# Attention output kept turned and scaled by separately taken sums, in two phases of an eleven-phase transformer kernel

### What is the reference?

```python
def _self_attn(h, w_qkv, b_qkv, w_so, b_so):            # the shifted phase: WIN 64, SHIFT 32
    qkv = jnp.roll(h @ w_qkv + b_qkv, -SHIFT, axis=1)
    ...                                                 # two windows of 64 tokens, 16 heads
    attn = jax.nn.softmax(scores, axis=-1)
    o = jnp.einsum('bnhqk,bnkhd->bnqhd', attn, v).reshape(B, L, C)
    return jnp.roll(o, SHIFT, axis=1) @ w_so + b_so

def _topk_cross_attn(h, ctx, w_q, b_q, w_kv, b_kv, w_co, b_co):   # the search phase: TOPK 16 of 77 keys
    ...
    top_s, top_i = jax.lax.top_k(scores, TOPK)
    attn = jax.nn.softmax(top_s, axis=-1)
    ...
    return o @ w_co + b_co                              # the result is gated and added to x
```

### What was edited?

In the shifted (window) and the search (top) phase all four chunks are multiplied into the turned output. The sums come from the exponentials: in the shifted phase VectorE sums chunks 1 to 3 and GpSimd chunk 0 by halving; in the search phase GpSimd shifts the 16 found scores, ScalarE exponentiates them, and GpSimd sums them. The inverse sums are widened to 128 columns, transposed, copied, and multiplied with the turned output into ONT. The shifted phase's channels are ordered by a permutation of the weights made on the host. In the other three kinds of attention the last value products are 32 instead of 128 columns wide. Several small products, products of zeros and PSUM copies move from one engine or place to another.

```diff
             def values(p, c, start=False, stop=False, j0=0, j1=CH):
...
             def last_values(p, half):
-                kind, n, c = PHASES[p], nk(PHASES[p]), NCH - 1
...
-                    for j in (2 * half, 2 * half + 1):
-                        at = (c * (CH + 1) + 2 + j) * VALS
-                        ins = pe.matmul(bank(last_bank(p), P * j, P * j + P), PT[0:n, c, j, :], flat[:, at - P:at],
-                                        start=True, stop=True)
+                n, c = nk(PHASES[p]), NCH - 1
+                for j in (2 * half, 2 * half + 1):
+                    ins = pe.matmul(bank(2, VALS * j, VALS * j + VALS), PT[0:n, c, j, :],
+                                    values_of(p)[0:n, c, 1 + j, :], start=True, stop=True)
...
+            def turn_over(p):
+                pe.wait_ge(over_wide_ready.sem, over_wide_ready.count(p))
+                pe.transpose(bank(over_bank(p), 0, P), over_wide[:, :], ident).then_inc(overT_done.sem, 1)
...
-            def project_out(p, more_cols=False):
-                l, name = LAYER[p], out_weight(p)
+            def project_out(p):
                 pe.wait_ge(on_ready.sem, on_ready.count(p, 2))
-                pe.transpose(bank(BQ, 0, P), ON[:, :], from_window if PHASES[p] == WINDOW else ident).then_inc(
-                    onT_done.sem, 1)
-                if more_cols:
-                    cols(1, "ada", 2, 4, 3)
+                pe.transpose(bank(BQ, 0, P), ON[:, :], ident).then_inc(onT_done.sem, 1)
+                if p == 0:
+                    pe.wait_ge(loaded["w0"], 16)
+                    pe.wait_ge(loaded["context"], 16)
+                    kv_products(0, 1).then_inc(made["kv0_made"], 1)
+                elif p == 1:
+                    cols(1, "ada", 1, 3, 3)
                 else:
                     idle(2, BXT)
+                add_output(p)
+
+            def add_output(p):
                 pe.wait_ge(onT_ready.sem, onT_ready.count(p))
...
@@ turned_attention (self, cross, rope) @@
+                elif p == 1:
+                    out_products(0, "co", BXT, 0).then_inc(made["co0_made"], 1)
...
-                if p == 0:
-                    pe.wait_ge(loaded["w0"], 16)
-                    pe.wait_ge(loaded["context"], 16)
-                    kv_products(0, 1).then_inc(made["kv0_made"], 1)
-                    out_products(0, "co", 3, 256).then_inc(made["co0_made"], 1)
-                    cols(0, "ada_ff", 0, 2, 3, 400).then_inc(made["cols0_made"], 1)
-                elif p == 1:
+                if p == 1:
                     pe.wait_ge(loaded["w1"], 16)
-                    cols(1, "ada", 0, 2, 3)
-                else:
+                    cols(1, "ada", 0, 1, 3)
+                elif p:
                     idle(3, BXT)
...
@@ weights_for @@
                 if p == 1:
+                    cols(0, "ada_ff", 0, 2, 3, 400).then_inc(made["cols0_made"], 1)
                     pe.wait_ge(gates_ready[0], 2)
                     m2_products(0, 0, BQ)
                     m2_products(0, 2, BSET).then_inc(made["m2_0_made"], 1)
-                    idle(2, BXT)
                 if p == 2:
-                    cols(1, "ada", 4, 9, 3).then_inc(made["cols1_made"], 1)
-                    idle(1, BXT)
+                    cols(1, "ada", 3, 9, 3).then_inc(made["cols1_made"], 1)
...
@@ window_attention @@
                 pe.wait_ge(pt_ready[2].sem, pt_ready[2].count(p))
-                values(p, 2, stop=True)
+                values(p, 2)
                 pe.wait_ge(pt_last_ready[0].sem, pt_last_ready[0].count(p))
-                last_values(p, 0)
-                turn_output(p)
+                values(p, 3, j1=2)
+                turn_over(p)
                 pe.wait_ge(pt_last_ready[1].sem, pt_last_ready[1].count(p))
-                last_values(p, 1)
+                values(p, 3, stop=True, j0=2)
                 attention_biases(p)
-                idle(3, BXT)
-                project_out(p)
+                idle(1, BXT)
+                add_output(p)
...
@@ top_attention @@
                 project(p)
+                idle(2, BSET)
...
                 transposes(p, 1)
                 idle(4, 1)
-                pe.wait_ge(pt_ready[1].sem, pt_ready[1].count(p))
-                values(p, 1)
-                idle(3, 1)
+                idle(5, 1)
                 pe.wait_ge(kept["e2o_a_kept"], 1)
                 pe.wait_ge(sel_last.sem, sel_last.count(p, 1))
                 transposes(p, 2)
+                pe.wait_ge(pt_ready[1].sem, pt_ready[1].count(p))
+                values(p, 1)
                 pe.wait_ge(sel_last.sem, sel_last.count(p, 2))
                 last_transposes(p, 0)
-                pe.wait_ge(pt_ready[2].sem, pt_ready[2].count(p))
-                values(p, 2, stop=True)
                 pe.wait_ge(sel_last.sem, sel_last.count(p, 3))
                 last_transposes(p, 1)
+                turn_over(p)
+                pe.wait_ge(pt_ready[2].sem, pt_ready[2].count(p))
+                values(p, 2)
                 pe.wait_ge(pt_last_ready[0].sem, pt_last_ready[0].count(p))
-                last_values(p, 0)
-                turn_output(p)
+                values(p, 3, j1=2)
                 pe.wait_ge(pt_last_ready[1].sem, pt_last_ready[1].count(p))
-                last_values(p, 1)
+                values(p, 3, stop=True, j0=2)
                 attention_biases(p)
-                idle(3, BXT)
-                project_out(p)
+                add_output(p)
...
@@ VectorE @@
+            def sum_window(p, c):
+                dve.wait_ge(wexp_done.sem, wexp_done.count(p, c + 1))
+                dve.tensor_reduce(sums[:, :, c], E[:, c, 0:CH // 2, :].rearrange("p i (h k) -> p (i h) k", h=2), AX.X,
+                                  ALU.add).then_inc(window_sums.sem, 1)
+
+            def over_window(p):
+                dve.wait_ge(window_sums.sem, window_sums.count(p, NCH - 1))
+                dve.wait_ge(window_halved.sem, window_halved.count(p, 6))
+                dve.reciprocal(over_sums[:, :, :].rearrange("p j c -> p (j c)"),
+                               sums[:, :, :].rearrange("p j c -> p (j c)")).then_inc(over_ready.sem, 1)
+                dve.wait_ge(over_ready.sem, over_ready.count(p))
+                dst, src = over_columns()
+                dve.tensor_copy(dst, src).then_inc(over_wide_ready.sem, 1)
+
+            def normalise_turned(p):
+                dve.wait_ge(overT_ready.sem, overT_ready.count(p))
+                dve.wait_ge(pv_done.sem, pv_done.count(p))
+                src = out_bank(p)
+                if PHASES[p] == TOP:
+                    dve.tensor_tensor(ONT[:, 0:P], bank(src, 0, P), OVER[:, :], ALU.mult).then_inc(onT_ready.sem, 1)
+                    return
+                dve.tensor_tensor(ONT[:, 0:SHIFT], bank(src, P - SHIFT, P), OVER[:, P - SHIFT:], ALU.mult)
+                dve.tensor_tensor(ONT[:, SHIFT:], bank(src, 0, P), OVER[:, :], ALU.mult).then_inc(onT_ready.sem, 1)
...
@@ GpSimd, in the search phase @@
                     cols2()
+                    shift_top(p, 0)
                     select(p, 0)
                     select(p, 1)
+                    sum_top(p, 0)
+                    shift_top(p, 1)
+                    sum_top(p, 1)
+                    over_top(p)
                     gates(2)
...
+            def sum_top(p, pair):
+                c0, half = 2 * pair, half_t[:, pair, :, :, :]
+                pool.wait_ge(top_exp.sem, top_exp.count(p, pair + 1))
+                add_halves(p, top_halved, 4 * pair, half, top_e[:, c0:c0 + 2, :, :], 16)
+                add_halves(p, top_halved, 4 * pair + 1, half[..., 0:4], half, 8)
+                add_halves(p, top_halved, 4 * pair + 2, half[..., 0:2], half, 4)
+                add_halves(p, top_halved, 4 * pair + 3, sums[:, :, c0:c0 + 2].rearrange("p j c -> p c j").unsqueeze(3), half, 2)
+
+            def over_top(p):
+                pool.wait_ge(top_halved.sem, top_halved.count(p, 8))
+                pool.tensor_tensor(over_sums[:, :, :].rearrange("p j c -> p (j c)"),
+                                   sums[:, :, :].rearrange("p j c -> p (j c)"),
+                                   minus_one[:, :].broadcast_to([P, H]), ALU.pow).then_inc(over_ready.sem, 1)
+                pool.wait_ge(over_ready.sem, over_ready.count(p))
+                dst, src = over_columns()
+                pool.tensor_copy(dst, src).then_inc(over_wide_ready.sem, 1)
...
@@ ScalarE, in the search phase @@
                     keep_e2o_a()
                     copy_pt(p, 0)
                     keep_e2o_b()
+                    exps_of_top(p, 0)
                     top_exps(p, 2)
+                    top_exps(p, 3)
+                    exps_of_top(p, 1)
                     copy_pt(p, 1)
-                    top_exps(p, 3)
-                    copy_pt(p, 2)
+                    preload(ACT.Silu, p)
                     copy_last_pt(p, 0)
-                    copy_last_pt(p, 1)
+                    copy_over(p)
```

(112 more changed lines are left out.)

56 lines of the change are left out of this document (27 added, 29 removed).

### What did one profiled run look like?

The page is one execution under the profiler, slowest core; times in us unless marked ns, Lnnn a source line. Parts: engine busy times, 40 slices in busy tenths (PEclk is TensorE's granted clock), DMA queues, the critical chain, the costliest instruction groups (busy, mean ns, idle before and its releaser), DMA issues.

```text
span 116.7 us, 2377 instructions; the slowest of 8 cores (113.0 to 116.7 us)
## 1 busy us (share of the span) xinstructions
PE 104.1 (89%) x899; PEld 76.9 (66%) x909; DVE 54.6 (47%) x248; ACT 59.5 (51%) x175; POOL 18.2 (16%) x44
## 2 busy tenths in 40 slices
PE   6979999899798889989999898969899899997980
PEld 2548886689684466569764666836785577786880
DVE  6536763442315742299973413425842173003372
ACT  5533603386357741353729563565533268357760
POOL 6700201000522000103950001011001000104000
PEclk9999999999999999996569999999999999999999
DMA  4799999991000000000000000000000000000000
GB/s 93 118 295 348 316 302 371 339 335 79 0 0 3 6 0 0 0 0 6 0 0 0 3 0 0 0 0 6 0 0 0 6 0 0 0 0 8 0 0 22
DMA packets 1883, 7.74 MB, mean 66 GB/s; under 512 B 464, under 2 KB 1232, under 8 KB 1488
## 3 DMA queue, kind: packets, MB, share of 16 engines
q1 hardware_dynamic: 1728, 7.53, 20.8%
q10 hardware_dynamic: 144, 0.07, 0.2%
HBM read 7.53 MB, written 0.07 MB: 65 GB/s over the span
## 4 chain that ended last, share of the span: by engine, by line
PE 67%; issue 12%; ACT 10%; DVE 4%; POOL 4%; ACTq 0%; POOLq 0%; DVEq 0%
PE PS L724 12%; PE PS L728 6%; PE PS L899 4%; PE PS L947 4%; POOL rstd L421 3%; PE PS L878 3%; PE PS L908 3%; PE PS L741 3%; PE PS L929 3%; PE PS L1156 3%; ACT HT L523 3%; PE PS L764 2%; PE PS L817 2%; DVE MX L1393 2%; ACT square L506 2%
## 5 line engine op out<-in xcount | busy, mean ns | idle before, releaser
L724 PE MATMUL PS<-zero_b 128*128 128x512 bf16 x70 | 22.7, 427 | 1.5 <-POOL zero_b L410 0.9
L421 POOL TENSOR_TENSOR rstd<-var_eps,minus_half 128x1 f32<-128x1 f32 x10 | 5.6, 558 | 69.6 <-ACT square L506 69.6
L1393 DVE TENSOR_REDUCE MX<-PS 128x4 f32<-128x512 f32 (+2 forms) x20 | 9.8, 544 | 7.9 <-PE PS L878 7.3
L724 PEld LDWEIGHTS PS<-zero_b 128*128 128x128 bf16 x80 | 8.6, 113 | 6.7 <-issue 3.7
L501 ACT ACT_TABLE_LOAD x8 | 10.3, 1283 | 0.1
L566 ACT ACTIVATE E<-PS,MX 128x128 f32<-128x128 f32 (+2 forms) x24 | 6.0, 342 | 7.5 <-DVE MX L1393 7.5
L899 PE MATMUL PS<-FIRST,MX 128*128 128x128 f32 (+1 forms) x48 | 6.9, 277 | 0.6 <-DVE MX L1393 0.5
L511 ACT ACTIVATE XN<-PS,rstd 128x128 f32<-128x128 f32 x9 | 3.3, 368 | 6.0 <-POOL rstd L421 6.0
L609 ACT ACTIVATE ONT<-PS 128x128 f32<-128x128 f32 x6 | 1.7, 278 | 9.2 <-PE PS L959 9.2
L908 PE MATMUL PS<-FIRST,E 128*77 128x128 f32 (+1 forms) x34 | 5.9, 290 | 0.4 <-ACT E L566 0.3
L899 PEld LDWEIGHTS PS<-FIRST,MX 128*128 128x128 f32 (+1 forms) x48 | 5.3, 141 | 1.5 <-DVE MX L1393 1.4
(11 more groups left out here) (277 smaller groups left out, 230.5 us busy)
## 6 DMA issues: line engine op xcount, KB each, us to landing
W<-in_w SPq DMA_DIRECT2D x1, 2052.5 KB, 22.7
W<-in_w SPq DMA_DIRECT2D x1, 1920.0 KB, 13.1
W<-in_w SPq DMA_DIRECT2D x1, 1600.0 KB, 17.6
W<-in_w SPq DMA_DIRECT2D x1, 768.0 KB, 6.9
W<-in_w SPq DMA_DIRECT2D x1, 320.0 KB, 5.9
W<-in_w SPq DMA_DIRECT2D x1, 192.0 KB, 4.9
W<-in_w SPq DMA_DIRECT2D x1, 128.0 KB, 3.3
TABLES<-in_tables SPq DMA_DIRECT2D x1, 128.0 KB, 13.0
```

The source lines that it names most:

```text
L421: pool.tensor_tensor(rstd[:, :], var_eps[:, :], minus_half[:, :], ALU.pow).then_inc(rstd_done.sem, 1)
L724: pe.matmul(bank(at, 0, 512), zero_b[:, :].broadcast_to([P, P]), zero_b[:, :].broadcast_to([P, 512]), start=True, stop=True)
L1393: dve.tensor_reduce(MX[:, c, :], bank(c, 0, CH * n).rearrange("p (h k) -> p h k", h=CH), AX.X, ALU.max, negate=True).then_inc(max_done.sem, 1)
```

### How fast was the old version?

| | |
|---|---|
| time, median of 3 runs | 118.54 us (118.45 to 118.57) |
| profiled execution: its time, its span | 118.46 us, 116.7 us (slowest core, core 0) |
| span of cores 0 to 7 | 116.7, 114.5, 116.3, 113.0, 115.3, 115.3, 115.2, 116.5 us |
| granted clock of cores 0 to 7, mean | 0.971, 1.000, 0.971, 1.000, 0.985, 0.984, 0.985, 0.971 |
| busy share of core 0 | TensorE 89%, its weight loads 66%, VectorE 47%, ScalarE 51%, GpSimd 16% |
| chain of waits, by engine | TensorE 67%, issue 12%, ScalarE 10%, VectorE 4%, GpSimd 4% |
| products of zeros (L724) | 70, 22.7 us busy |

### What did the forecast say?

At each attention's end, TensorE's queued work and the path through VectorE and ScalarE were taken to count. Savings of 1.0 (shifted), 1.2 (search), 1.2 (narrower products) and 0.6 (self) sum to 4.0 us: 114.5 us, range 112.5 to 116.6.

### Faster or slower?

Run time went down by 0.67%.

| | before | after |
|---|---|---|
| time, median of 4 runs each | 118.50 us (118.30 to 118.57) | 117.62 us (117.53 to 117.81) |
| ratio to before, with its 95% interval | | 0.9933 (0.9911 to 0.9955) |
| profiled execution: time, span of the slowest core | 118.46, 116.7 us | 117.55, 115.8 us |

A forecast was written before the change was run, and what follows sets the result against it.

The forecast's parts named there:

- the price of GpSimd's chain in the search phase: Search phase: GpSimd's small sums 0.2 to 0.4 us each, its chain ending near 66.4 us, the turned sums near 66.8.
- The predicted saving of 1.2 us: End of the search phase: the product into x lands near 67.9 us instead of 69.16, about 1.2 us saved.
- The clock: Granted clock on all cores: may add or take, which core falls can't be told, left at no gain.
- the ways to a slower kernel: Strongest: removed fillers idle TensorE, clock falls again for 3 us, GpSimd's chain doubles: 119.7 us; chance of slower 0.06.
- The shifted phase: Its end, from output copy to product into x, 2.67 us before: product near 44.95 instead of 46.00, about 1.0 us saved.
- The work moved out of the end of the self phase: First of the four phases: ON's transpose no longer waits behind the next phase's work, about 0.6 us saved.
- Narrower last products: Self, both cross and rope phases: a pair at 32 columns takes a third of 0.6 us, about 0.3 us saved each.
- The rope phase: One of the four phases with narrower last products: about 0.3 us saved.

### Why was the prediction wrong?

The direction was right and the size was not: 114.5 us was predicted, in a range from 112.5 to 116.6, and the kernel took 117.62 us against 118.50 before. Of the 3.1 us that are missing from the forecast 4.0 us, 1.07 are in the search phase (0.13 us saved where 1.2 were forecast) and 1.13 in the glu phase behind it, which had no term.

**The main cause.** In the search phase the change lets GpSimd raise 16 sums per partition to the power -1. That instruction takes 2.93 us. TensorE waits for its result ahead of everything that is left of the phase and stands for 2.98 us; on all eight cores of the profiled execution the granted clock then falls to 0.50 (1.2 GHz), on seven of them for about 6.8 us, within 62.4 to 71.2 us, and on one for 3.4 us, so that the rest of this phase and the beginning of the next one run slowly. With VectorE taking the reciprocal (0.24 us) and the widening copy behind it, and nothing else changed, the kernel took 113.25 us. With the power kept and 13 products of zeros put into TensorE's wait it took 115.40 us. So of the 4.4 us between 117.62 and 113.25, 2.2 us are the fall of the clock (117.62 to 115.40) and 2.15 us are the wait itself (115.40 to 113.25), which agrees with the wait's own length, 0.78 us in place of 2.98. With the old search phase put back the kernel took 114.30 us: as written, the search part of the change costs 3.3 us and eats most of what the rest brings.

The Trainium skill, page "TensorE: Matmul & The Clock Gate", section "What's actually happening", says that the throttled level is the default and that activity lifts it; by that rule a long standstill brings the clock down, and the runs agree, since filling the standstill with products of zeros kept it at 1.00. It is not without exception: over eight executions of two kernels with this standstill the clock stayed up on one core of 64.

**The step that failed: the price of GpSimd's chain in the search phase.** The prediction gave each of its small sums 0.2 to 0.4 us, and this held (0.21 to 0.32 us). But it let the whole chain end 1.0 us after VectorE's last selection (66.4 against 65.4 us) without a price for the power, which is no sum. In the changed kernel the sums are ready 0.1 us after the last selection (61.1 against 61.0 us) and the widened inverses 3.4 us after it (64.4 us), of which the power is 2.93. Rows of before bore on it and were not used for this. On GpSimd of core 0 an addition takes 0.20 us for nine elements per partition, and the power of -1/2 in every norm takes 0.57 us for one:

```profile
54.23 0.20 POOL L443 TENSOR_TENSOR AG<-cols_raw,FIRST 128x9 f32<-128x9 f32 x1 [6.68 <-ACT cols_raw L614]
70.13 0.57 POOL L421 TENSOR_TENSOR rstd<-var_eps,minus_half 128x1 f32<-128x1 f32 x1 [10.15 <-ACT square L506]
```

No row gave the power's price at 16 elements, but the warning was there. The predicted saving of 1.2 us would have been right in kind, not in size: with the reciprocal the search phase takes 19.6 us, against 20.36 us on cores of before with a steady clock, 0.76 us less.

**The clock: named, but in the wrong place.** The prediction left the clock at no gain and put its fall among the ways to a slower kernel, through removed products of zeros. Two things happened. The early fall, between 52 and 60 us on six cores of the profiled execution of before, is on no core of the profiled executions of the changed kernel and of its six variants. It had cost the slowest core 2.8 us (23.15 against 20.36 us in the search phase). And a new one came, through the standstill, which cost 2.2 us. The two nearly cancel.

Why the early fall went is open. The two products of zeros that the change put behind the projection are not the reason, as two kernels without them do not fall there either: one with VectorE's reciprocal (113.10 us) and one with the old search phase (114.30 us). The new ending of the search phase isn't the reason either, as the second of these has the old one. Two candidates are left. One is in the search phase itself: nine products that make the next layer's columns are 128 instead of 48 columns wide in the changed kernel and in every variant; on core 0 of the kernel before they run from 51.25 to 53.5 us, and the clock falls at 53.3. The other is what changed in the phases ahead of it, which also start the search phase about 2 us earlier. No run took these apart.

**What luck would have done.** With the reciprocal the change takes 113.25 us, which is inside the predicted range. That would not have made the prediction's account right. The terms that it named come to about 2.7 us of the forecast 4.0 (1.21 shifted, 0.76 search, 0.55 self, 0.18 cross, 0.09 second cross, less 0.13 in rope), and the early fall, which it had left at nothing, gives another 2.8. Together they are 5.4 us, by phases of single cores, beside the 5.25 us between 118.50 and 113.25.

**The shifted phase: right.** Forecast was a saving of 1.0 us; the phase went from 12.70 to 11.49 us, 1.2 us. VectorE's sums took 0.41 us each, as estimated (0.4).

**The work moved out of the end of the self phase: about right.** Forecast were 0.6 us for the earlier transpose beside 0.3 us for narrower products. The second norm starts 0.55 us earlier from slowest core to slowest core. This start differs by 1.5 us among the cores of before, so this number is a weak one; in the medians of the eight cores it went from 18.69 to 17.52 us, 1.17 us earlier.

**Narrower last products: right sign, wrong size.** Forecast were 0.3 us in each of four phases, 1.2 us in all, on the thought that a product of 32 columns takes a third of one of 128. A pair of them went from 0.61 to 0.53 us. With the wide form put back, each of the three later phases grew by 0.08 to 0.09 us and the kernel took 117.83 us. A product here also needs its stationary operand loaded, and the weight loads of such a pair take 0.52 us in both forms. That fits a floor set by the loads; no run changed the loads to show it. The Trainium skill, page "TensorE: Matmul & The Clock Gate", section "LDWEIGHTS (loading the stationary operand)", counts the time of a load by the columns of the stationary operand alone; by that rule narrowing the moving operand changes nothing of it, and the trace agrees.

**The rope phase.** Forecast were 0.3 us saved; it got 0.13 us longer (13.62 to 13.75 us) although the narrow products give 0.09 us there. Its only other difference is the order on TensorE: the maxima of chunk 2 are now subtracted ahead of the transposes of chunk 0. VectorE's first copy of the transposed weights, counted from the start of the phase's norm, then starts at 9.06 instead of 8.61 us, and its copy of the output at 10.52 instead of 10.30. That this costs the 0.2 us is argued from these times and was not tried. The second cross phase has the same change of order and pays nothing for it that can be seen: it got 0.09 us shorter, which is what the narrow products give there.

### What carries over to other kernels?

Price every new instruction by its operation, not by its bytes: an operation of a kind that stands nowhere else on that engine at that size needs its own measured row, and a one-element row of the same operation that is dear is a warning. When an instruction that waits on another engine is put ahead of ready work in TensorE's list, ask how long TensorE may stand there, because the standstill can be charged twice, once as a wait and once as a slow clock in the phases behind it. To tell the two charges apart, fill the wait with useless products: what that gives back is the clock's share.

### What did the runs show of the hardware that was not expected?

- GpSimd's power took 2.93 us for 128x16 and 0.57 us for 128x1, so each further element per partition cost about 0.16 us ((2.93 - 0.57) / 15). Its addition of 128x128 took 0.40 us and its widening copy to 128x128 0.29 us. VectorE's reciprocal of the same 128x16 took 0.24 us.
- The Trainium skill, page "GPSIMD Engine Reference", section "Elementwise — side-by-side cycle accounting", gives about 2.6 cycles per element for GpSimd's additions; an estimate from it, at the 1.2 GHz that the page gives in "Specifications", is 0.03 us for 16 elements beyond the fixed part, and the power of this trace is far above that.
- At the lower clock the eight value products took 1.08 us instead of 0.64, and the glu phase, whose code is the same, 6.96 instead of 5.83 us with its beginning at that clock.
- A standstill of TensorE of 2.98 us was followed by a fall of the granted clock on 63 of 64 cores, in eight executions of two kernels that have it; the same kernel with the standstill filled, and one in which it is 0.78 us long, had no fall.
- On the same kernel the early fall of the clock came and went by core: before the change, search took 20.4 us on two cores, 21.5 us on three and 23.2 us on three, within one execution.
